# Unread TensorE products in the waits of a fused vision-transformer kernel, with a new list of steps

## The chip, the cores and the metric

The kernel runs on one core of one Trainium2 chip. The metric is the device time of one execution in microseconds. Five engines take part, each with a program of its own and semaphores between them: PE (TensorE, matrix products; PEld is its loading of weights), DVE (VectorE), ACT (ScalarE), POOL (GpSimd) and SP (SyncE, which here only issues DMAs).

## The reference

Two images of 3x64x64 pixels become 256 tokens each, 32 text tokens are appended (288 tokens of width 192), and two attention layers and two expert layers follow, each after a layernorm and each added to what it got.

```
h = concat([tokens(x), txt])                 # pixels gathered along a Hilbert curve, three patch sizes, one projection
h = h + taylor_attention(layernorm(h))       # 12 heads, weights 1 + s + s^2/2, causal
h = h + one_of_3_experts(layernorm(h))       # per image: softmax of the mean token, the best expert
h = h + topk_attention(layernorm(h))         # 12 heads, each row keeps its scores >= its 115th largest, softmax
h = h + two_of_8_experts(layernorm(h))       # per token: gelu(x @ down) @ up, weighted, then a layernorm
```

All products are float32.

## The kernel before, in words

Tokens lie on the 128 partitions in three pieces (128, 128 and 32). Image 0 and image 1 go through the layers a little apart, so that one fills the waits of the other.

One string, `PLAN`, is the list of steps. A word is a step with its numbers: `qk.0.1.2` is layer 0, image 1, block 2 of the products for queries and keys; `tile.2.3.5` is batch 2, round 3, tile 5. Each engine walks the same list in this order and issues its own instructions of each step (on PE the loop is `for name, *args in ORDER`), so the order on every engine is fixed by hand; a wait of one instruction holds up all that stands behind it on its engine.

- `image` (PE: `image`, `pick_pixels`, `turn_pixels`, `levels`, `fuse`, L821 to L887) makes the tokens. It stands first and its order is not in the list. DVE's `tokens_out` (L1270) adds a bias and stores the tokens; before the first layernorm DVE waits for the weights of both attention layers to land (`loaded(dve, "att0")`, `loaded(dve, "att1")`), which SP issues only after POOL's gathered pixels have landed.
- `stats`, `norm`, `turn` are a layernorm and a transposition (PE L894, copies to SBUF by ACT L667 and DVE L1323).
- `qk` (L917), `v` and `proj` (L928), `scores0` (L950), `weigh0`, `values0` (L967), `y_copy`, `y_norm` (L977), `turn_att` are the attention layers.
- `up0` (L1000), `down0` (L1014, L1015), `gate0`, `add0` are the first expert layer.
- The top-115 attention works in six batches (two images, three groups of four heads), of nine tiles of 128 rows each. `part` makes the scores (L1040, L1032), `spread1` (L1051, L1052) their spread. Rounds 1 to 3 count how many scores lie above a guess (ACT L737, some on DVE L1476) and POOL draws the bracket in (L553 to L569); round 4 marks, subtracts (POOL L602) and takes the eight next values (DVE L1498). `pick` and `found` (PE L1088, one product that sums the hits) end it: DVE's `check` branches on that sum before round 5, in which ACT takes exponentials (L708), DVE masks (L1531), PE transposes (L1060), ACT copies (L716) and PE multiplies with the values (`values1`, L1079). The batches overlap: while one is in round 5, the next is in rounds 3 and 4.
- `gate1`, `logits1`, `z` (L1111), `up1` (L1127), `add1` (DVE L1587), `finish` are the second expert layer and the last layernorm.

PSUM has eight banks. Banks 0 to 4 are a ring: `plan_banks` numbers all uses in the order of the list, use n gets bank n modulo 5, `bank(...)` waits until the use five before it has been emptied, `full` and `filled` hand the bank on. Bank 5 holds the first attention's output and bank 6 the second's (`y_bank`). Bank 7 and a piece of bank 5 are `token_out`: image 1's `down0` and image 0's `up1` write there, not in the ring, so that each `up1.0.e` waits for the semaphore `out1_added`, which DVE's `add1.0.(e-1)` raises.

Of the kernel before, what the change touches and what calls it, by code (L numbers as in the profile page):

```python
# [37 lines left out]
P = 128  # L38
IMG, TXT = 256, 32
# [3 lines left out]
D = 192  # L43
# [24 lines left out]
RING = 5  # L68
# [5 lines left out]
LAG = 3  # L74

# [37 lines left out]
turn.2.0 turn_att.0.1 proj.0.1 stats.1.1 norm.1.1 qk.1.0.0-5 enter.0.0 token_sum.1.1 route0.1 turn.1.1 part.0.0.4 spread1.0 part.0.4.4 part.0.8.1
v.1.0 leave.0.0 enter.1.0 part.1.0.4 part.1.4.4 part.1.8.1 leave.1.0 enter.0.1 tile.0.1.0-6 up0.1.0-5 down0.1.0-2 tile.0.1.7-8 leave.0.1 enter.0.2
tile.0.2.0-2 enter.1.1 tile.0.2.3-8 leave.0.2 tile.1.1.0-8 leave.1.1 enter.0.3 tile.0.3.0-8 leave.0.3 enter.2.0 part.2.0.4 gate0.1 add0.1 stats.2.1
enter.1.2 tile.1.2.0-3 part.2.4.4 part.2.8.1 leave.2.0 tile.1.2.4-8 leave.1.2 norm.2.1 turn.2.1 qk.1.1.0-2 enter.0.4 tile.0.4.0-4 enter.1.3
tile.1.3.0-2 enter.2.1 tile.2.1.0-1 qk.1.1.3-5 enter.3.0 v.1.1 tile.2.1.2-8 leave.2.1 tile.1.3.3-7 part.3.0.4 part.3.4.4 part.3.8.1 enter.2.2
tile.2.2.0-2 tile.0.4.5-6 spread1.1 leave.3.0 tile.1.3.8 leave.1.3 tile.0.4.7 enter.4.0 part.4.0.4 part.4.4.4 tile.2.2.3-8 leave.2.2 enter.3.1
tile.3.1.0-4 tile.0.4.8 next8.0.7-8 pick.0 found.0 hits.0 enter.0.5 tile.0.5.0 enter.1.4 tile.1.4.0-1 tile.0.5.1-2 tile.1.4.2-3 tile.0.5.3-5
tile.1.4.4-5 tile.0.5.6-8 drain.0.9-11 leave.0.5 y_copy.1.0.0 enter.2.3 tile.1.4.6-8 next8.1.7-8 pick.1 found.1 hits.1 enter.1.5 tile.1.5.0  # L120
tile.2.3.0-5 part.4.8.1 leave.4.0 enter.5.0 part.5.0.4 part.5.4.4 part.5.8.1 leave.5.0 tile.3.1.5-8 leave.3.1 enter.4.1 tile.4.1.0-3 tile.1.5.1-2
tile.2.3.6-8 leave.2.3 tile.4.1.4-7 tile.1.5.3-8 drain.1.9 enter.2.4 tile.2.4.0-4 tile.4.1.8 leave.4.1 enter.5.1 tile.5.1.0-8 leave.5.1 drain.1.10-11
enter.3.2 tile.3.2.0 tile.2.4.5-6 y_norm.1.0.0 tile.2.4.7 leave.1.5 y_copy.1.0.1 y_norm.1.0.1 tile.3.2.1-8 tile.2.4.8 leave.3.2 enter.3.3 tile.3.3.0-8
leave.3.3 enter.4.2 tile.4.2.0-2 next8.2.7-8 pick.2 found.2 hits.2 enter.2.5 tile.2.5.0-2 enter.3.4 tile.3.4.0-2 tile.2.5.3-7 tile.3.4.3-4 tile.2.5.8
drain.2.9 tile.3.4.5-8 next8.3.7 tile.4.2.3-7 drain.2.10-11 leave.2.5 y_copy.1.0.2 y_norm.1.0.2 tile.4.2.8 leave.4.2 enter.5.2 tile.5.2.0-1 enter.4.3
tile.4.3.0-3 next8.3.8 pick.3 found.3 hits.3 enter.3.5 tile.3.5.0 turn_att.1.0 proj.1.0 stats.3.0 tile.5.2.2-6 tile.4.3.4-5 tile.3.5.1-2 tile.4.3.6-8
tile.3.5.3-6 leave.4.3 enter.4.4 tile.3.5.7-8 drain.3.9 tile.4.4.0 norm.3.0 tile.5.2.7-8 leave.5.2 drain.3.10 tile.4.4.1-2 turn.3.0 gate1.0 z.0.0-3
enter.5.3 tile.4.4.3-8 next8.4.7-8 pick.4 found.4 hits.4 drain.3.11 leave.3.5 enter.4.5 tile.4.5.0 logits1.0 route1.0 up1.0.0 add1.0.0 tile.4.5.1
y_copy.1.1.0 y_norm.1.1.0 up1.0.1 tile.5.3.0-8 leave.5.3 tile.4.5.2 add1.0.1 tile.4.5.3 up1.0.2 add1.0.2 tile.4.5.4-8 drain.4.9-11 leave.4.5
y_copy.1.1.1 enter.5.4 tile.5.4.0-7 up1.0.3 add1.0.3 z.0.4-7 tile.5.4.8 next8.5.7-8 pick.5 found.5 up1.0.4 hits.5 enter.5.5 tile.5.5.0-8 drain.5.9-11  # L130
leave.5.5 add1.0.4 y_norm.1.1.1 y_copy.1.1.2 y_norm.1.1.2 turn_att.1.1 proj.1.1 stats.3.1 up1.0.5 add1.0.5 up1.0.6 norm.3.1 turn.3.1 gate1.1 add1.0.6
up1.0.7 add1.0.7 finish.0 z.1.0-3 logits1.1 route1.1 up1.1.0 add1.1.0 up1.1.1 add1.1.1 up1.1.2 add1.1.2 up1.1.3 add1.1.3 z.1.4-7 up1.1.4 add1.1.4
up1.1.5 add1.1.5 up1.1.6 add1.1.6 up1.1.7 add1.1.7 finish.1
# [44 lines left out]
def plan_banks():  # L178

    keys = []  # L180
    for name, *args in ORDER:
# [9 lines left out]
        elif (name, args[0]) == ("up1", 1):  # L191
# [14 lines left out]
def fusion_program(nc, a, out):  # L206
# [3 lines left out]
    with ctx:  # L210
# [165 lines left out]
        token_out = [banks[:, 7, 0:2 * D], banks[0:TXT, 5, 0:D]]  # L376
# [426 lines left out]
        def _(pe):  # L803
            def bank(*key):

                k, n = USES[key]
                if n:
                    pe.wait_ge(bank_free[k], n)
                return banks[:, k, :]
# [15 lines left out]
            def image():  # L825
# [3 lines left out]
                pe.wait_ge(sem("ident"), 2)  # L829
                pe.wait_ge(sem("seq1_ready"), 1)  # L830
# [172 lines left out]
            def down0(b, c):  # L1003
# [8 lines left out]
                p = token_out[part] if b else bank("down0", b, part)  # L1012
# [101 lines left out]
            def up1(b, e):  # L1114
# [82 lines left out]
        def _(dve):  # L1197
# [601 lines left out]
```

## Time and profile before

| | |
|---|---|
| three runs | 404.26, 404.29 and 401.15 us, median 404.26 |
| the profiled execution | 400.94 us |
| its span, first to last instruction | 399.0 us |
| TensorE clock granted over the span | 0.822 of full |

The profile is of one execution. Times in it count from the first instruction. TensorE has two clock levels, 1.2 and 2.4 GHz; 0.50 in a row is the lower one throughout. A float32 product stands in the trace as two MATMUL rows, a transposition as one, so the counts behind the x are twice the products of the code except for transpositions. A row's duration goes from an instruction's start to its modelled end; in a stream the next one starts earlier than that.

### The profile page before, as it was taken

The numbers are of one execution on the slowest core, as the hardware profiler recorded it, in microseconds if no ns is written. First come the engines' busy times: TensorE is split into PE (matmuls) and PEld (weight loads), VectorE is DVE, ScalarE is ACT, GpSimd is POOL, SyncE is SP. The second block draws the span as 40 slices with busy tenths as digits, with TensorE's granted clock in tenths as the row PEclk, the third lists the DMA queues.
The fourth block names the chain that finished last, engine by engine and source line by source line (L and its number), as shares of the span: only waits on it lengthen the run. The fifth ranks groups of instructions, "written<-read, shape, count | busy, mean of one in ns | idle before, by whom it ended". The sixth has DMA issues, their size and how long they took to land.

```text
span 399.0 us, 6395 instructions
## 1 busy us (share of the span) xinstructions
PE 297.4 (75%) x1998; PEld 216.5 (54%) x1998; DVE 249.9 (63%) x863; ACT 195.8 (49%) x526; POOL 122.5 (31%) x292
## 2 busy tenths in 40 slices
PE   2889787979979998489475730536887898699992
PEld 2764465757657765267253520424565675468771
DVE  5952537445156453788898796684887795564425
ACT  3121045138013169656657785768757659035120
POOL 6780200100016023574532664350560330120001
PEclk9955599988998699596558565585799999999998
DMA  6337000040000400000000000056000000000000
GB/s 209 59 83 179 0 0 3 0 118 3 2 0 2 120 0 2 2 0 2 1 0 2 2 2 1 0 164 155 0 2 0 3 1 2 2 0 24 0 0 22
DMA packets 9305, 11.64 MB, mean 29 GB/s; under 512 B 2980, under 2 KB 7414, under 8 KB 9270
## 3 DMA queue, kind: packets, MB, share of 16 engines
q1 hardware_dynamic: 8758, 11.00, 10.2%
q0 software_dynamic: 512, 0.22, 0.4%
q8 instruction: 16, 0.26, 0.3%
q14 instruction: 19, 0.16, 0.1%
HBM read 10.77 MB, written 0.44 MB: 28 GB/s over the span
## 4 chain that ended last, share of the span: by engine, by line
PE 46%; DVE 25%; ACT 10%; issue 9%; POOL 8%; DMA 1%; DVEq 1%; POOLq 0%; SPq 0%; ACTq 0%
PE banks L1127 6%; PE banks L1111 6%; ACT signs L737 5%; PE banks L917 5%; PE banks L928 4%; PE banks L1000 3%; DVE work L1476 3%; DVE below L1498 3%; DVE ps L1531 3%; PE banks L1040 2%; PE banks L950 2%; ACT sq L687 2%; PE banks L1014 2%; DVE score_store L1456 1%; PE banks L894 1%
## 5 line engine op out<-in xcount | busy, mean ns | idle before, releaser
L737 ACT ACTIVATE signs<-score_store,bracket 128x288 bf16<-128x288 f32 x138 | 71.7, 522 | 26.1 <-DVE bracket L1469 15.8
L593 POOL TENSOR_SCALAR var<-moments 128x3 f32<-128x3 f32 x10 | 3.0, 297 | 158.2 <-DVE moments L1289 158.1
L1060 PE MATMUL banks<-ident,ps 128*128 128x128 f32 x162 | 34.8, 362 | 18.6 <-DVE ps L1531 18.5
L602 POOL TENSOR_TENSOR work<-score_store,work 128x288 f32<-128x288 f32 x36 | 27.2, 762 | 44.4 <-DVE work L1476 44.0
L1060 PEld LDWEIGHTS banks<-ident,ps 128*128 128x128 f32 x162 | 23.8, 182 | 30.1 <-DVE ps L1531 26.6
L1127 PE MATMUL banks<-score_store,zT 128*128 128x192 f32 (+1 forms) x192 | 36.6, 335 | 2.4 <-DVE xhat L1587 2.4
L1531 DVE SCALAR_TENSOR_TENSOR ps<-score_store,thr,es 128x288 f32<-128x288 f32 x54 | 27.9, 539 | 16.1 <-ACT es L708 13.3
L716 ACT ACTIVATE psT<-banks 128x384 f32<-128x384 f32 x54 | 25.8, 487 | 20.1 <-PE banks L1060 19.9
L1127 PEld LDWEIGHTS banks<-score_store,zT 128*128 128x128 f32 (+1 forms) x192 | 26.2, 163 | 10.9 <-issue 8.6
L1111 PE MATMUL banks<-xT,score_store 128*128 128x288 f32 x128 | 32.0, 408 | 0.0
L917 PE MATMUL banks<-xT,w_qk 128*128 128x288 f32 x96 | 27.9, 451 | 1.7 <-DVE xT L1323 1.7
L1587 DVE SCALAR_TENSOR_TENSOR xhat<-banks,w,xhat 128x192 f32<-128x192 f32 (+1 forms) x48 | 17.0, 407 | 17.9 <-PE banks L1127 17.7
L1476 DVE TENSOR_SCALAR_CACHE_REDUCE work<-score_store,bracket 128x288 f32<-128x288 f32 x54 | 27.2, 510 | 1.5
L756 ACT ACTIVATE zT<-banks,b_z 128x288 f32<-128x288 f32 x32 | 16.0, 501 | 24.6 <-PE banks L1111 24.6
L1111 PEld LDWEIGHTS banks<-xT,score_store 128*128 128x128 f32 x128 | 24.1, 190 | 7.3 <-issue 0.9
L708 ACT ACTIVATE es<-score_store,nbias 128x288 f32<-128x288 f32 x54 | 27.8, 528 | 0.0
L1498 DVE MAX8 below<-work 128x8 f32<-128x288 f32 x54 | 24.2, 455 | 3.8 <-POOL work L602 3.7
L737 ACT ACTIVATION_READ_ACCUMULATOR signs<-score_store,bracket 128x1 f32 x138 | 25.9, 188 | 0.0
L917 PEld LDWEIGHTS banks<-xT,w_qk 128*128 128x128 f32 x96 | 20.0, 213 | 8.8 <-issue 3.1
L1456 DVE TENSOR_SCALAR_CACHE_REDUCE score_store<-banks 128x289 f32<-128x289 f32 x54 | 21.2, 453 | 3.7 <-PE banks L1040 2.1
L1040 PE MATMUL banks<-keys,queries 32*128 32x289 f32 x96 | 18.5, 597 | 3.3 <-DVE score_store L1456 2.0
L687 ACT ACTIVATE sq<-banks,ones_col 128x480 f32<-128x480 f32 x24 | 13.9, 661 | 10.3 <-PE banks L950 10.3
(209 smaller groups left out, 586.5 us busy)
## 6 DMA issues: line engine op xcount, KB each, us to landing
score_store<-in_w_z SPq DMA_DIRECT2D x8, 192.0 KB, 5.2
score_store<-in_w_u SPq DMA_DIRECT2D x8, 192.0 KB, 6.9
w_qk<-in_w_qk SPq DMA_DIRECT2D x2, 576.0 KB, 5.3
score_store<-in_w_up SPq DMA_DIRECT2D x4, 288.0 KB, 3.9
score_store<-in_w_dn SPq DMA_DIRECT2D x2, 576.0 KB
score_store<-in_rows SPq DMA_DIRECT2D x1, 640.0 KB, 6.0
score_store<-in_rows SPq DMA_DIRECT2D x2, 256.0 KB, 2.8
score_store<-in_rows SPq DMA_DIRECT2D x1, 512.0 KB, 4.3
```

The costliest lines, as they stand in the source:

```text
L602: pool.tensor_tensor(w, scores[:, i // NG, (i % NG) * GT + t, 0:T], w, ALU.subtract).then_inc(sem("pool_subs"), 1)
L708: act.activation(es[:, n % PR, :], scores[:, b, at, 0:T], ACT.Exp, scale=1.0 / TINY, bias=nbias[:, b, at:at + 1]).then_inc(sem("es_ready"), 1)
L716: out_of(act.activation(psT[:, n % PTR, :], p[:, 0:TP], ACT.Copy), "pt", i, t)
L737: act.activation(signs[:, n % 2, :], scores[:, b, at, 0:T], ACT.Sign, scale=-1.0, bias=bracket[:, b, 0, 0, at:at + 1], accum_out=bracket[: ...
L917: mm = pe.matmul(p[:, 0:T], w_qk[i][:, kc, j, :], xT[:, b, kc, 0:T], start=(kc == 0), stop=(kc == 1))
L1040: mm = pe.matmul(p[:, 0:T + 1], queries[r:r + 32, b, g, at:at + P], keys[r:r + 32, b, g, 0:T + 1], start=True, stop=True, tile_position=(r ...
L1060: mm = pe.transpose(p[:, kc * P:(kc + 1) * P], ps[:, n % PR, kc * P:(kc + 1) * P], ident[:])
L1111: mm = pe.matmul(p[:, 0:T], w_z[:, e, kc, f * P:(f + 1) * P], xT[:, b, kc, 0:T], start=(kc == 0), stop=(kc == 1))
L1127: mm = pe.matmul(p[0:m, at:at + D], zT[:, n % ZG, f, c * P:c * P + m], w_u[:, e, f, :], start=(f == 0), stop=(f == 1))
L1476: return dve.tensor_scalar(marks, tile_row(i, t), bracket[:, b, 0, 0, at:at + 1], -AIM, ALU.is_ge, ALU.add, accum_out=bracket[:, b, 0, 1, ...
L1498: step(dve.max(below[:, (i % NG) * GT + t, 0:8], work[:, n % WORK, :]))
L1531: dve.scalar_tensor_tensor(ps[:, n % PR, 0:T], tile_row(i, t), thr[:, i // NG, at:at + 1], es[:, n % PR, :], ALU.is_ge, ALU.mult).then_inc ...
```

## The change

Three things.

1. A helper `unread` on PE issues products of the identity with itself, 128x128 by 128x128, into columns 384 to 511 of bank 7, which nobody reads. They wait for nothing of their own once the identity is there. `image` gets 3, 3, 1, 3, 1 and 9 of them at six places; 97 words `spare.N` in the list issue three each (N only tells the words apart). That is 20 + 291 = 311 products.
2. Image 0's `up1` takes two uses of the ring for each expert, as image 1's does already; the semaphores `out1_ready` and `out1_added` go. Image 1's `down0` keeps a place of its own, now in bank 6 and the piece of bank 5 (`down_out`). Bank 6 is also the second attention's output, so the first `values1` waits for `down_added`.
3. The list is written anew. All engines walk the new list.

```diff
-RING = 5
+RING_BANKS = (0, 1, 2, 3, 4)
+RING = len(RING_BANKS)
+UNREAD = 3
 PLAN = """
-image stats.0.0 norm.0.0 stats.0.1 turn.0.0 norm.0.1 qk.0.0.0-5 scores0.0.0 v.0.0 scores0.0.1 weigh0.0.0 turn.0.1 values0.0.0 y_copy.0.0.0 weigh0.0.1
+image stats.0.0 norm.0.0 stats.0.1 turn.0.0 norm.0.1 spare.2 qk.0.0.0-5 scores0.0.0 v.0.0 weigh0.0.0 turn.0.1 scores0.0.1 weigh0.0.1 spare.0
...
-        elif (name, args[0]) == ("up1", 1):
+        elif name == "up1":
             keys += [(name, *args, part) for part in range(2)]
...
-        token_out = [banks[:, 7, 0:2 * D], banks[0:TXT, 5, 0:D]]
+        down_out = [banks[:, 6, 0:2 * D], banks[0:TXT, 5, 0:D]]
...
+            def unread(count):
+
+                for _ in range(count):
+                    pe.matmul(banks[:, 7, 2 * D:2 * D + P], ident[:], ident[:], start=True, stop=True)
...
                 pe.wait_ge(sem("ident"), 2)
+                unread(3)
                 pe.wait_ge(sem("seq1_ready"), 1)
...
                 turn_pixels(0)
+                unread(3)
                 emptied(pe, "o1")
                 emptied(pe, "o2")
                 levels(0)
+                unread(1)
                 fuse(0)
                 turn_pixels(1)
+                unread(3)
                 levels(1)
+                unread(1)
                 fuse(1)
+                unread(9)
                 pe.wait_ge(sem("pads_set"), 7)
...
             def values1(i, first, count):
                 b, g = divmod(i, NG)
                 if g == 0 and first == 0:
                     for part in range(2):
                         emptied(pe, "v", 1, b, part)
+                    if b == 0:
+                        pe.wait_ge(sem("down_added"), 2)
...
             def up1(b, e):
-                if b == 0:
-                    pe.wait_ge(*((sem("out1_added"), 2 * e) if e else (sem("down_added"), 2)))
                 for part in range(2):
-                    p = bank("up1", b, e, part) if b else token_out[part]
+                    p = bank("up1", b, e, part)
...
-                    if b:
-                        full(mm, "up1", b, e, part)
-                    else:
-                        mm.then_inc(sem("out1_ready"), 1)
+                    full(mm, "up1", b, e, part)
...
+                elif name == "spare":
+                    unread(UNREAD)
```

The rows below are of PE's program. The changed kernel has other line numbers: L877 is the unread product, L902 and L903 are L886 and L887, L910 is L894, L933 is L917, L944 is L928, L993 is L977, L1076 is L1060, L1097 is L1079, L1106 is L1088, L1142 is L1127, L1113 is L1095, L1129 is L1111.

First, the end of `image`, the first transposition after it and the products for queries and keys, before:

```order
L886 MATMUL banks<-score_store 128x192
L887 MATMUL banks<-score_store 128x192
L886 MATMUL banks<-score_store 128x192
L887 MATMUL banks<-score_store 128x192
L894 MATMUL banks<-ident,xhat 96x128 x6
L917 MATMUL banks<-xT,w_qk 128x288 x12
```

and after:

```order
L877 MATMUL banks<-ident 128x128
L902 MATMUL banks<-score_store 128x192
L903 MATMUL banks<-score_store 128x192
L902 MATMUL banks<-score_store 128x192
L903 MATMUL banks<-score_store 128x192
L877 MATMUL banks<-ident 128x128 x9
L910 MATMUL banks<-ident,xhat 96x128 x6
L877 MATMUL banks<-ident 128x128 x3
L933 MATMUL banks<-xT,w_qk 128x288 x12
```

One unread product comes before the four products of `fuse(1)`, nine behind them and three behind the transposition.

Second, the stretch in the middle of the top-115 attention around the product that sums batch 2's hits, before:

```order
L1079 MATMUL banks<-psT,vals 32x32 x12
L977 MATMUL banks<-ident,y_sb 128x128 x6
L1088 MATMUL banks<-ones_col,hits 1x1
L1060 MATMUL banks<-ident,ps 128x128 x18
L1079 MATMUL banks<-psT,vals 32x128 x12
```

and after:

```order
L877 MATMUL banks<-ident 128x128 x12
L1097 MATMUL banks<-psT,vals 32x32 x12
L993 MATMUL banks<-ident,y_sb 128x128 x3
L877 MATMUL banks<-ident 128x128 x6
L993 MATMUL banks<-ident,y_sb 128x128 x3
L877 MATMUL banks<-ident 128x128 x24
L1106 MATMUL banks<-ones_col,hits 1x1
L877 MATMUL banks<-ident 128x128 x15
L1076 MATMUL banks<-ident,ps 128x128 x12
L877 MATMUL banks<-ident 128x128 x3
L1076 MATMUL banks<-ident,ps 128x128 x6
L1097 MATMUL banks<-psT,vals 32x128 x12
```

Sixty unread products now stand among these rows; the others keep their order.

Third, the last projection (L928, L944), the transposition behind it and image 0's last experts, before:

```order
L928 MATMUL banks<-w_o,attT 32x192 x2
L1127 MATMUL banks<-score_store,zT 128x192 x4
L1127 MATMUL banks<-score_store,zT 32x192 x2
L1127 MATMUL banks<-score_store,zT 128x192 x4
L1127 MATMUL banks<-score_store,zT 32x192 x2
L894 MATMUL banks<-ident,xhat 96x128 x6
L1095 MATMUL banks<-xT,w_g 96x288 x2
L1127 MATMUL banks<-score_store,zT 128x192 x4
L1127 MATMUL banks<-score_store,zT 32x192 x2
L1111 MATMUL banks<-xT,score_store 128x288 x16
```

and after:

```order
L944 MATMUL banks<-w_o,attT 32x192 x2
L1142 MATMUL banks<-score_store,zT 128x192 x4
L1142 MATMUL banks<-score_store,zT 32x192 x2
L1142 MATMUL banks<-score_store,zT 128x192 x4
L1142 MATMUL banks<-score_store,zT 32x192 x2
L910 MATMUL banks<-ident,xhat 96x128 x6
L877 MATMUL banks<-ident 128x128 x6
L1113 MATMUL banks<-xT,w_g 96x288 x2
L1129 MATMUL banks<-xT,score_store 128x288 x16
```

Before, an expert of image 0 stands between the gate's product and image 1's block of 16 products; after, none does, and six unread products stand ahead of the gate. The two experts after the projection are `up1.0.5` and `up1.0.6` before, `up1.0.6` and `up1.0.7` after.

## Rows read from the trace of the kernel before

**Rows 1.** The page: busy time of each engine, and TensorE's clock in 40 slices.
```profile
PE 297.4 (75%) x1998; PEld 216.5 (54%) x1998; DVE 249.9 (63%) x863; ACT 195.8 (49%) x526; POOL 122.5 (31%) x292
...
PEclk9955599988998699596558565585799999999998
```
**Rows 2.** Busy time by stretch: length, each engine's busy time (instructions), clock, DMA share, GB/s.
```profile
21.40:48.70 27.30, 23.18 (x98) 14.29 (x97) 11.33 (x37) 4.38 (x14) 10.31 (x19) 0.50 0.38 95
48.70:86.20 37.50, 30.64 (x291) 23.36 (x289) 19.08 (x55) 13.10 (x28) 1.11 (x2) 1.00 0.04 10
86.20:93.00 6.80, 5.62 (x69) 4.39 (x72) 4.56 (x8) 4.07 (x8) 0.00 (x0) 0.50 0.41 127
...
127.20:137.40 10.20, 10.20 (x45) 7.95 (x44) 4.80 (x24) 0.76 (x3) 1.19 (x2) 0.50 0.40 118
...
150.00:290.00 140.00, 82.68 (x585) 57.60 (x583) 104.69 (x392) 100.65 (x327) 66.22 (x191) 0.66 0.09 23
```
**Rows 3.** The same for the five stretches at the lower clock between 161 and 284.
```profile
sum 95.60, PE 53.75 PEld 38.07 DVE 70.44 ACT 64.30 POOL 43.70; mean PE 10.75 PEld 7.61 DVE 14.09 ACT 12.86 POOL 8.74
```
**Rows 4.** What PE waited for from 150 to 290: total, times, longest.
```profile
PE banks L1088 <- DVE hits L1508: 21.4, 4, 10.7
PE banks L1060 <- DVE ps L1531: 15.8, 11, 3.0
```
**Rows 5.** The chain that ended last, 181 to 278, PE's longest pieces: start, length.
```profile
181.53 2.08 PE banks L1040 x5
...
188.08 0.44 PE banks L1052 x2
...
216.66 2.46 PE banks L1040 x8
219.12 1.28 PE banks L1032 x2
...
256.18 2.18 PE banks L1060 x9
...
259.80 0.74 PE banks L1060 x3
...
273.39 4.33 PE banks L928 x12
```
**Rows 6.** PE's timeline: groups of 128-column transpositions, start, length, [wait before].
```profile
251.80 2.18 PE L1060 MATMUL banks<-ident,ps 128*128 128x128 f32 x9 [3.01 <-DVE ps L1531]
...
338.02 0.55 PE L1060 MATMUL banks<-ident,ps 128*128 128x128 f32 x3 [0.25 <-DVE ps L1531]
...
351.25 0.86 PE L894 MATMUL banks<-ident,xhat 128*96 128x128 f32 x6
```
**Rows 7.** The chain that ended last, 22 to 53.
```profile
22.32 3.57 PE banks L851 x32
...
38.83 0.94 PE banks L886 x2
...
42.67 1.50 PE banks L894 x6
...
45.01 7.87 PE banks L917 x24
```
**Rows 8.** DVE's timeline, two rows of the image stage: start, length, [wait before].
```profile
36.75 0.17 DVE L1637 TENSOR_SCALAR b_q<-b_qk 128x3 f32<-128x3 f32 x1 [2.96 <-DMA own_rows<-in_own_rows]
...
38.87 0.36 DVE L1270 TENSOR_TENSOR resid<-banks,score_store 128x192 f32<-128x192 f32 x1 [1.32 <-PE banks L887]
```
**Rows 9.** The chain that ended last, 349 to 364.
```profile
349.01 2.31 PE banks L1127 x12
351.32 0.81 PE banks L894 x6
...
354.14 2.07 PE banks L1127 x12
356.21 7.96 PE banks L1111 x32
```

More of the change, by code:

```diff
@@ L113 @@
[L113 to L132, printed above, removed]
@@ new lines @@
+y_norm.0.1.1 down0.0.0 gate0.0 y_copy.0.1.2 y_norm.0.1.2 down0.0.1-2 add0.0 stats.2.0 turn_att.0.1 norm.2.0 proj.0.1 turn.2.0 spare.10 stats.1.1
+norm.1.1 qk.1.0.0-5 token_sum.1.1 turn.1.1 route0.1 enter.0.0 v.1.0 part.0.0.4 spread1.0 part.0.4.4 part.0.8.1 spare.8 leave.0.0 enter.1.0 part.1.0.4
+part.1.4.4 part.1.8.1 leave.1.0 enter.2.0 enter.0.1 tile.0.1.0-6 up0.1.0-5 spare.82 tile.0.1.7-8 leave.0.1 enter.0.2 tile.0.2.0-8 leave.0.2 gate0.1
+part.2.0.4 enter.1.1 tile.1.1.0-8 leave.1.1 enter.0.3 down0.1.0-2 add0.1 stats.2.1 part.2.4.4 spare.67 spare.32 tile.0.3.0-8 leave.0.3 enter.1.2
@@ new lines @@
+spare.39 spare.19 tile.1.2.0-3 norm.2.1 part.2.8.1 enter.0.4 spare.16 spare.28 tile.1.2.4 spare.5 spare.18 turn.2.1 spare.86 leave.2.0 tile.0.4.0-2
+enter.2.1 tile.1.2.5-8 leave.1.2 tile.2.1.0 tile.0.4.3-4 qk.1.1.0-5 tile.0.4.5 enter.1.3 spare.83 tile.2.1.1 v.1.1 tile.0.4.6 spare.1 tile.0.4.7
+spare.36 spare.49 spare.85 spare.37 tile.2.1.2-4 spare.11 tile.2.1.5-8 leave.2.1 tile.1.3.0-7 tile.0.4.8 enter.3.0 part.3.0.4 spread1.1 enter.2.2
+tile.2.2.0 spare.80 spare.24 next8.0.7-8 pick.0 spare.94 part.3.4.4 part.3.8.1 spare.21 found.0 hits.0 spare.46 tile.1.3.8 leave.1.3 enter.0.5
@@ new lines @@
+tile.0.5.0 leave.3.0 enter.4.0 part.4.0.4 spare.25 spare.52 spare.89 tile.0.5.1 spare.42 tile.2.2.1-8 leave.2.2 tile.0.5.2-3 enter.1.4 tile.1.4.0-1
+tile.0.5.4 spare.14 spare.38 tile.0.5.5-6 tile.1.4.2 enter.3.1 spare.91 tile.1.4.3 tile.0.5.7-8 spare.57 spare.60 tile.3.1.0 spare.44 enter.2.3
+spare.84 tile.1.4.4-8 tile.3.1.1-3 drain.0.9-11 leave.0.5 y_copy.1.0.0 part.4.4.4 spare.12 part.4.8.1 leave.4.0 spare.55 spare.20 spare.92 spare.13
+next8.1.7-8 pick.1 found.1 hits.1 enter.1.5 tile.1.5.0 tile.2.3.0 enter.5.0 part.5.0.4 spare.90 spare.15 spare.31 tile.1.5.1 tile.3.1.4-8 leave.3.1
@@ new lines @@
+spare.51 enter.4.2 spare.47 spare.30 spare.65 tile.5.1.7-8 leave.5.1 hits.2 enter.2.5 tile.2.5.0-2 enter.3.4 tile.2.5.3-4 tile.3.4.0-1 spare.17
+tile.2.5.5-6 spare.93 tile.4.2.0-1 tile.3.4.2-3 tile.2.5.7-8 drain.2.9 tile.3.4.4-8 spare.70 spare.95 tile.4.2.2-4 drain.2.10-11 leave.2.5
+y_copy.1.0.2 y_norm.1.0.2 spare.22 spare.41 tile.4.2.5-6 spare.54 tile.4.2.7-8 leave.4.2 enter.5.2 tile.5.2.0-8 leave.5.2 spare.73 spare.77
+next8.3.7-8 pick.3 found.3 hits.3 turn_att.1.0 enter.4.3 tile.4.3.0 enter.3.5 spare.50 spare.96 spare.71 tile.3.5.0 tile.4.3.1-3 proj.1.0 stats.3.0
@@ new lines @@
+spare.66 tile.3.5.1 spare.56 spare.23 spare.34 tile.4.3.4-8 leave.4.3 tile.3.5.2 norm.3.0 tile.3.5.3 spare.72 tile.3.5.4-8 enter.5.3 enter.4.4
+tile.4.4.0 turn.3.0 drain.3.9-11 leave.3.5 y_copy.1.1.0 tile.5.3.0-3 tile.4.4.1-5 gate1.0 z.0.0-3 tile.4.4.6-8 next8.4.7-8 pick.4 found.4 hits.4
+enter.4.5 y_norm.1.1.0 logits1.0 spare.59 tile.4.5.0-1 tile.5.3.4-8 leave.5.3 tile.4.5.2 route1.0 up1.0.0 add1.0.0 up1.0.1 add1.0.1 up1.0.2
+tile.4.5.3-4 enter.5.4 tile.5.4.0 add1.0.2 up1.0.3 tile.4.5.5-6 tile.5.4.1-2 add1.0.3 tile.4.5.7-8 drain.4.9-11 leave.4.5 y_copy.1.1.1 z.0.4-6
@@ new lines @@
+tile.5.4.3-8 next8.5.7-8 pick.5 found.5 hits.5 enter.5.5 tile.5.5.0 z.0.7 up1.0.4 add1.0.4 tile.5.5.1-4 spare.48 tile.5.5.5-8 y_norm.1.1.1
+drain.5.9-11 leave.5.5 spare.40 y_copy.1.1.2 y_norm.1.1.2 up1.0.5 add1.0.5 turn_att.1.1 proj.1.1 stats.3.1 norm.3.1 up1.0.6 add1.0.6 up1.0.7 add1.0.7
+turn.3.1 spare.63 spare.79 finish.0 gate1.1 z.1.0-3 logits1.1 route1.1 up1.1.0 add1.1.0 up1.1.1 add1.1.1 up1.1.2 add1.1.2 up1.1.3 add1.1.3 z.1.4-7
+up1.1.4 add1.1.4 up1.1.5 add1.1.5 up1.1.6 add1.1.6 up1.1.7 add1.1.7 finish.1
@@ L1011, in down0 @@
                 part, m, at = c // 2, SIZES[c], D * (c % 2)
-                p = token_out[part] if b else bank("down0", b, part)
+                p = down_out[part] if b else bank("down0", b, part)
                 for f in range(NF):
@@ L1590, in add_expert1 @@
                 for part in range(2):
-                    if b:
-                        p = filled(dve, "up1", b, e, part)
-                    else:
-                        dve.wait_ge(sem("out1_ready"), 2 * e + part + 1)
-                        p = token_out[part]
+                    p = filled(dve, "up1", b, e, part)
                     if part == 0:
@@ L1598, in add_expert1 @@
                     ins = add(1 + part, p)
[L1599 to L1602 removed]
+                    out_of(ins, "up1", b, e, part)
             def sums_there(b, e):
[L1606 to L1610 removed]
+                emptied(dve, "up1", b, e, 0)
+                emptied(dve, "up1", b, e, 1)
             def finish(b):
```

32 lines of the change are left out of this document (11 added, 21 removed).

## The prediction, made before the changed kernel was run

> **What bounds the kernel now.** I read the page first. PE is the busiest engine, 297.4 us of 399.0, and the row of its clock holds six dips to half [rows 1]. So the next view is the busy time by stretch, cut where the clock changes [rows 2]. It shows two kinds of half-clock stretch. From 21.4 to 48.7, from 86.2 to 93.0 and from 127.2 to 137.4 PE is busy most of the time and still runs at 1.2 GHz. From 150 to 290, the middle of the top-115 attention, no engine is full (DVE 104.69 of 140 us, ACT 100.65, PE 82.68), and the mean clock is 0.66. Five stretches there, 95.6 us together, lie at 1.2 GHz, and PE is busy for 53.75 us of them [rows 3]. The waits say what PE did there: 21.4 us in four waits for the hits of a batch, one of 10.7 us, and 15.8 us for masked tiles [rows 4].
>
> A slow PE costs time only where the chain that ended last runs through it. In the half-clock part of the middle that is four places [rows 5]: 181.53 to 188.52 (7.0 us, scores and spread), 216.66 to 220.40 (3.7 us, scores), 256.18 to 260.54 (4.4 us, transpositions and values) and 273.39 to 277.72 (4.3 us, a projection). Together 19.4 us. In the image stage the chain is almost all PE from 22.3 to 40.7, and again in the 7.87 us of queries and keys [rows 7].
>
> **The price of an unread product.** No row of before shows one; rows of the same 128 columns do. Nine transpositions at 1.2 GHz took 2.18 us, six at 2.4 GHz 0.86 us and three 0.55 us [rows 6]. From three to six is 0.31 us, about 0.11 each in a stream at full clock. At half clock it is twice that, 0.21, and nine times 0.21 with a tail of 0.3 gives the 2.18 of the row. A product is two MATMUL rows, so it takes 0.22 us at full clock and 0.43 at half; a `spare` of three takes 0.65 or 1.3, and alone in a wait 0.86, as the six of the row. All 311 add 68 us to PE at full clock and 134 at half.
>
> **Image stage.** Three products fit before the first transposition, in a wait of about their length, and the clock should then outlast the 3.57 us product group L851 and halve it: 1.7 us won. After that I expect the clock to fall all the same, since these stretches show that a busy PE is not enough: 23.18 of 27.30 us busy, and 0.50 throughout [rows 2]. At half clock the next eight products cost 3.4 us, of which about 1.1 lie in waits for ACT. So `fuse(1)` ends 0.6 us later. The nine behind it take 3.9 us and end about 2 us after the transposition's input is there; but they run densely, which should bring the clock up sooner: the transposition then takes 0.86 instead of 1.50 us [rows 6, 7], and queries and keys 6.0 instead of 7.87, by the 0.249 us per row of L1111 at full clock (7.96 over 32) times 24 rows [rows 7, 9]. Sum: 0.6 + 2.0 - 0.6 - 1.9, about 0. If the clock holds all the way, a DMA takes PE's place: DVE waits until 36.75 for the second layer's weights before it may make the statistics, and the add that now starts at 38.87 [rows 8] could start about 1.4 us earlier, no more. With the 2.5 us of the last two terms that is -3.9. If the clock does not rise even after the nine, it is +3. I take 0.
>
> **First attention and expert, 48.7 to 127.** PE stands idle 6.9 us of the 37.5 before 86.2 [rows 2]. The new list spreads image 1's blocks of `qk.0.1` over these waits, where before five of them stood in one row behind `proj.0.0`; five `spare`s (3.3 us) stand around 80 to 93. Kept warm, the 5.62 us of PE in the stretch from 86.2 take 2.8 less. What is late next is DVE's and ACT's work on the scores. I take -3.5, between 0 and -6 (all 2.8, and 3.2 of the 6.9).
>
> **127 to 137.** PE is the whole stretch, 10.2 us at half clock. At best it loses 5.1, at worst nothing. `v.1.0` now stands ahead of the scores, which fills the approach with wide products, but the spread's products (one to four columns) follow at once and the only `spare` is behind them. I take -3.
>
> **The middle.** 83 of the 97 `spare`s stand here. At full clock PE's own work is 82.68 - 53.75/2 = 55.8 us and theirs 83 x 0.65 = 54: 110 of 140 us, so they fit, and they replace waits that were 57 us in the sum. The 19.4 us of chain halve to 9.7. Against that, PE takes its instructions in order: a product that stands where no wait is any more delays what is behind it, a mask or copy waits for that, and with 83 places a few will miss. I take 2.7 us off and get -7. If the new list also closes waits of the other engines, PE's 110 us leave room down to some 126, -14; if the misses win, +10. The wait for `down_added` ahead of the first `values1` costs nothing: image 1's first expert is done before batch 0's round 5.
>
> The Trainium skill, page "TensorEngine Tiling (Array Packing)", section "Key Properties", says that a change of tiling mode drains the engine, which speaks against wide products between tiled ones. By the order of the changed program three places have tiled products on both sides of an unread group, six more changes; at the page's word that is a cost with no number on it, under 1 us by any transposition's length here, and the sum stays.
>
> **290 to 399.** Image 0's eight `up1` no longer wait for one bank, but they share the ring with transposed tiles; I count that 0 (-2 to +2). At the end two experts run between the projection and the last transposition, in the time DVE and POOL need for the layernorm, and none between gate and `z.1.0`. Before, the transposition stood behind `up1.0.6`, which ended at 351.32, and `up1.0.7` held up `z.1.0` by 2.07 us [rows 9]. The six unread products take 1.3 us while DVE, which now has two adds ahead of its copy, is late anyway. I take the 2.1 of `up1.0.7`, between 0 and -4.
>
> **Sum.** 0 - 3.5 - 3 - 7 + 0 - 2.1 = -15.6 us on the profiled execution's 400.94 us: 385.3. The median of the runs is 404.26, 0.8% above that execution; in the same ratio this is 388.5, and I say 388.
>
> **Rivals.** *PE becomes the bound (slower).* If identity products don't hold the clock in the middle, each `spare` takes 1.3 us. PE's work there is 110 us times (1 + h), h being the share at half clock; it reaches the 140 us of before at h = 0.27. Before, h was 95.6/140 = 0.68. At h = 0.5 it is 165 us, 25 more; with -8.6 of the other terms that is 417, or 421 as a median. For it: nothing in the rows shows what such a product does to the clock. Against it: the clock was full wherever wide products ran densely, as from 290 on. Chance 0.13.
>
> *The middle stays as long as it is (no change).* Its chain is mostly DVE, ACT and POOL, and a faster PE only waits longer, while the image stage comes out at +3 and the 127 stretch at 0. Then 3 - 3.5 + 0 + 0 - 2.1 = -2.6, 398, or 402 as a median. For it: DVE and ACT are busier than PE in the middle [rows 2], and PE has 57 us of waits there. Against it: 19.4 us of that chain are PE's [rows 5]. Chance 0.14. The Trainium skill, page "Perfetto Trace Analysis", section "Identifying Performance Opportunities", says that a kernel generally improves with its most-contended engine; in the middle that is DVE, and by that rule this rival would hold.
>
> *The list does more than the clock.* All terms at their good ends: -3.9 - 6 - 5.1 - 14 - 2 - 4 = -35, 366, or 369. I give 0.15 to anything under 378.
>
> The forecast itself, 378 to 399, has 0.58.
>
> **How the numbers follow.** A measurement of this kernel tells about 1% from no change, 4 us. Forecast and third rival are faster, 0.73; the second rival 0.14; the first 0.13. The range from 374 to 406 leaves out the better half of the third rival and most of the first.
>
> **What would show it.** Right: the clock above 0.9 on average from 150 to 290, the unread rows near 0.11 us apart, the waits for hits and masked tiles down from 37 us to under 15, the pieces of rows 5 at half length, `z.1.0` starting about 8 us after the last projection instead of 10. In the image stage, `fuse` still at half clock, or else DVE waiting for own_rows longer than 2.96 us. Wrong: half clock between the `spare`s; PE over 90% busy in the middle with DVE waiting for it; or PE's waits in the middle as long as before.

## The result: 376.9 us, 6.6% less

Five runs of the changed kernel took 374.4 to 381.31 us, median 376.9; beside them the kernel before had a median of 404.29. The ratio is 0.934, with a 95% interval from 0.928 to 0.940. The forecast was 388, its range 374 to 406. Ratios and intervals leave out the executions that are over 1.5% longer than the quickest of their kernel and ran at a lower clock, the medians count all, and the profiled execution, 381.31 us, is one of the longer ones (clock 0.954; 0.967 to 0.973 in the three quickest). A dip to half clock lies in it from 129.8 to 140.0 us. Its stages are compared with the profiled 400.94 us of before.

The page after, the rows that answer to [rows 1]: busy time of each engine and the clock in 40 slices.

```profile
PE 334.7 (88%) x2620; PEld 269.0 (71%) x2620; DVE 248.0 (65%) x863; ACT 198.0 (52%) x528; POOL 124.2 (33%) x292
...
PEclk9999899989978869999999999999998998999997
```

PE has 622 rows more, two for each of the 311 products, and the sixes and fives of the clock's row are nearly gone. The other engines did what they did before.

Stretches that answer to those of [rows 2] (the first is the image stage's at full clock), and the middle cut at its own ends, 131.8 (first sign on ACT, L742) and 270.8 (first `gate1.0` on PE, L1113); in before these are 137.8 and 290.3.

```profile
10.30:41.00 30.70, 23.70 (x172) 18.35 (x170) 17.39 (x47) 5.87 (x15) 18.35 (x26) 1.00 0.42 103
48.70:86.20 37.50, 34.42 (x342) 27.71 (x344) 19.72 (x54) 16.48 (x33) 1.11 (x2) 0.95 0.05 11
...
131.80:270.80 139.00, 126.52 (x1149) 106.05 (x1145) 109.57 (x420) 108.86 (x351) 71.00 (x207) 0.97 0.09 24
150.00:290.00 140.00, 126.53 (x1159) 107.29 (x1158) 118.66 (x447) 109.18 (x344) 74.87 (x207) 0.99 0.09 24
```

The middle of the kernel before, in the same view:

```profile
137.80:290.30 152.50, 94.03 (x638) 65.43 (x637) 111.60 (x424) 109.94 (x352) 69.59 (x205) 0.69 0.08 22
```

In the middle the clock is 0.97 instead of 0.69, PE is busy for 91% of it, and DVE and ACT do the same work in 139.0 instead of 152.5 us.

By stage (starts of `qk.1.0`, first sign, `gate1.0`, last projection, end of the last `up1`, in the two profiles):

| stage | forecast | measured |
|---|---|---|
| image, to the end of `qk.0.0` (52.87, now 50.20) | 0 | -2.7 |
| to `qk.1.0` (118.62, now 114.32) | -3.5 | -1.6 |
| to the first sign (137.79, now 131.81) | -3 | -1.7 |
| middle, to `gate1.0` (290.32, now 270.84) | -7 | -13.5 |
| to the last projection (343.78, now 326.39) | 0 | +2.1 |
| to the end of `up1` (391.75, now 372.26) | -2.1 | -2.1 |
| sum | -15.6 | -19.5 |

PE's timeline at the end, from the last projection to `z.1.0-3`, shows two experts in one stretch between projection and transposition and none behind the gate. Before, two stood there as well, the second of them after a wait (it is the one in [rows 9]), and a third behind the gate.

```profile
326.39 2.31 PE L944 MATMUL banks<-w_o,attT 96*128 96x192 f32 x12 [0.69 <-ACT attT L672]
328.63 4.60 PE L1142 MATMUL banks<-score_store,zT 128*128 128x192 f32 x24
333.16 0.98 PE L910 MATMUL banks<-ident,xhat 128*96 128x128 f32 x6
333.98 1.50 PE L877 MATMUL banks<-ident 128*128 128x128 f32 x12
335.74 1.18 PE L1113 MATMUL banks<-xT,w_g 128*96 128x288 f32 x4 [0.25 <-DVE xT L1337]
336.76 7.92 PE L1129 MATMUL banks<-xT,score_store 128*128 128x288 f32 x32
```

From the end of the projection, 328.70, to `z.1.0` it is 8.06 us, 10.05 before. The twelve unread rows end at 335.48, before the copy of DVE for which the gate waits until 335.74.

### The profile page after: what moved, and what is told of

Its sections match the earlier page's. It is cut to its first block and busy times, and to the rows that moved or that the text cites. A ratio compares the mean times of both kernels' runs of the same rounds, so it can differ in the third digit from the quotient of the medians.

```text
span 379.5 us, 7646 instructions
## 1 busy us (share of the span) xinstructions
PE 334.7 (88%) x2620; PEld 269.0 (71%) x2620; DVE 248.0 (65%) x863; ACT 198.0 (52%) x528; POOL 124.2 (33%) x292
## 3 DMA queue, kind: packets, MB, share of 16 engines
q1 hardware_dynamic: 8758, 11.00, 10.4%
## 5 line engine op out<-in xcount | busy, mean ns | idle before, releaser
L877 PE MATMUL banks<-ident 128*128 128x128 f32 x622 | 83.6, 287 | 0.0
L742 ACT ACTIVATE signs<-score_store,bracket 128x288 bf16<-128x288 f32 x138 | 71.7, 522 | 20.1 <-DVE bracket L1483 13.3
L877 PEld LDWEIGHTS banks<-ident 128*128 128x128 f32 x622 | 77.5, 199 | 4.9 <-issue 3.8
L1142 PE MATMUL banks<-score_store,zT 128*128 128x192 f32 (+1 forms) x192 | 36.9, 338 | 0.0
L1076 PE MATMUL banks<-ident,ps 128*128 128x128 f32 x162 | 27.8, 299 | 9.7 <-DVE ps L1545 9.7
L1142 PEld LDWEIGHTS banks<-score_store,zT 128*128 128x128 f32 (+1 forms) x192 | 27.0, 167 | 8.6 <-issue 6.7
L1129 PE MATMUL banks<-xT,score_store 128*128 128x288 f32 x128 | 32.2, 408 | 0.0
L1076 PEld LDWEIGHTS banks<-ident,ps 128*128 128x128 f32 x162 | 18.8, 149 | 16.5 <-DVE ps L1545 14.1
L1129 PEld LDWEIGHTS banks<-xT,score_store 128*128 128x128 f32 x128 | 24.1, 190 | 6.8 <-issue 0.3
L933 PE MATMUL banks<-xT,w_qk 128*128 128x288 f32 x96 | 26.0, 424 | 0.6 <-DVE xT L1337 0.6
L742 ACT ACTIVATION_READ_ACCUMULATOR signs<-score_store,bracket 128x1 f32 x138 | 26.0, 188 | 0.0
L933 PEld LDWEIGHTS banks<-xT,w_qk 128*128 128x128 f32 x96 | 18.6, 201 | 5.6 <-issue 0.8
```

Source lines behind the costliest of these rows:

```text
L742: act.activation(signs[:, n % 2, :], scores[:, b, at, 0:T], ACT.Sign, scale=-1.0, bias=bracket[:, b, 0, 0, at:at + 1], accum_out=bracket[: ...
L877: pe.matmul(banks[:, 7, 2 * D:2 * D + P], ident[:], ident[:], start=True, stop=True)
L933: mm = pe.matmul(p[:, 0:T], w_qk[i][:, kc, j, :], xT[:, b, kc, 0:T], start=(kc == 0), stop=(kc == 1))
L1076: mm = pe.transpose(p[:, kc * P:(kc + 1) * P], ps[:, n % PR, kc * P:(kc + 1) * P], ident[:])
L1129: mm = pe.matmul(p[:, 0:T], w_z[:, e, kc, f * P:(f + 1) * P], xT[:, b, kc, 0:T], start=(kc == 0), stop=(kc == 1))
L1142: mm = pe.matmul(p[0:m, at:at + D], zT[:, n % ZG, f, c * P:c * P + m], w_u[:, e, f, :], start=(f == 0), stop=(f == 1))
```

## The experiments

Twelve further kernels ran. The unread products are no part of the output, so a kernel without them computes the same. This table has the median, the ratio to the kernel before with its interval, and from each profile the length of the middle (first sign to `gate1.0`) with its clock.

| kernel | us | ratio | middle, clock |
|---|---|---|---|
| before | 404.29 | 1 | 152.5, 0.69 |
| old list, ring | 404.98 | 1.010 (1.008 to 1.013) | 152.5, 0.69 |
| old list, ring, products in its waits | 398.74 | 0.994 (0.990 to 0.998) | 150.8, 0.94 |
| new list in front, no products | 397.62 | 0.988 (0.977 to 0.998) | 148.7, 0.66 |
| new list behind, no products | 390.34 | 0.965 (0.956 to 0.975) | 142.4, 0.69 |
| new list, no products | 383.98 | none | 142.1, 0.66 |
| changed, without the image's 20 | 379.56 | 0.950 (0.942 to 0.959) | 134.8, 1.00 |
| changed, one product a place | 378.55 | 0.937 (0.928 to 0.946) | 138.1, 0.83 |
| changed | 376.9 | 0.934 (0.928 to 0.940) | 139.0, 0.97 |
| changed, transposes | 376.95 | 0.931 (0.922 to 0.941) | 136.3, 1.00 |
| changed, five a place | 411.01 | 1.021 (1.013 to 1.029) | 165.3, 0.99 |
| changed, later wait | 370.5 | 0.919 (0.912 to 0.927) | 136.4, 1.00 |
| the same, two a place | 370.06 | 0.911 (0.904 to 0.918) | 140.7, 0.91 |
| later wait, no products | 384.48 | 0.944 (0.937 to 0.952) | 142.0, 0.66 |

For the new list without products no interval is on record; beside it the kernel before had a median of 404.93.

### The new list alone

All calls of `unread` and all words `spare` are taken out of the changed kernel.

```diff
-image stats.0.0 norm.0.0 stats.0.1 turn.0.0 norm.0.1 spare.2 qk.0.0.0-5 scores0.0.0 v.0.0 weigh0.0.0 turn.0.1 scores0.0.1 weigh0.0.1 spare.0
+image stats.0.0 norm.0.0 stats.0.1 turn.0.0 norm.0.1 qk.0.0.0-5 scores0.0.0 v.0.0 weigh0.0.0 turn.0.1 scores0.0.1 weigh0.0.1 values0.0.0 qk.0.1.0
...
-                unread(3)
```

> The changed kernel with its new list and the ring for image 0's experts, without any of the 311 unread products. Clock theory (the gain is PE's clock, the list only makes room): mean granted clock back to 0.80 to 0.86 and a ratio to before of 0.98 to 1.01. List theory (the new order gives most of it): ratio 0.94 to 0.96, with the same low clock.

Measured: 383.98 us, 21 of the 27 us or so that the whole change gives, at a clock as low as before. The page and the middle of this kernel:

```profile
PEclk9965599987999679687556585655799999999998
```
```profile
131.80:273.90 142.10, 96.25 (x649) 66.48 (x646) 109.81 (x422) 108.58 (x351) 71.58 (x208) 0.66 0.09 23
```

The middle's fives and sixes are there as in [rows 1], and the middle is still 10.4 us shorter than before. So most of the gain is the new list, here with the ring.

### Without the products of the image stage

```diff
-                unread(3)
...
-                unread(9)
```

> The changed kernel without the 20 unread products of the image stage; the 97 words of the list stay. By the prediction's term for this stage (0) the ratio stays at 0.934. By the changed kernel's trace (full clock from 10.3 to 41 us, DVE waiting 7.1 us for own_rows) the stage loses the clock again: first block of queries and keys about 2.5 us later, ratio 0.938 to 0.945.

Measured: 379.56 us, and a ratio of 0.950, above both expectations. The two intervals just miss each other. By the medians the 20 products are worth 2.7 us, by the ratios some 6; the profiles show 1.8 of it, since the first queries and keys end at 51.99 here and at 50.20 in the changed kernel. The middle of this profile has full clock throughout and takes 134.8 us, 4.2 less than in the changed kernel's profile, whose middle begins at half clock (to 140.0).

### The old list, with the ring, and with products in its waits

The list of before, in which only `add1.0.4` had to move up ahead of `enter.5.5`, since the ring's banks must come free; then the same with the image's 20 products and 89 words `spare`, placed in PE's waits of over 0.65 us as the profile of before shows them.

```diff
-leave.5.5 add1.0.4 y_norm.1.1.1 y_copy.1.1.2 y_norm.1.1.2 turn_att.1.1 proj.1.1 stats.3.1 up1.0.5 add1.0.5 up1.0.6 norm.3.1 turn.3.1 gate1.1 add1.0.6
+y_copy.1.1.1 enter.5.4 tile.5.4.0-7 up1.0.3 add1.0.3 z.0.4-7 tile.5.4.8 next8.5.7-8 pick.5 found.5 up1.0.4 hits.5 add1.0.4 enter.5.5 tile.5.5.0-8
```

> The list of before (one word, add1.0.4, moved up next to its up1 so that the ring does not block) with image 0's expert outputs in the ring and no unread product. The ring alone: both theories 0.99 to 1.01. If the ring itself were what helps at the end, 0.98 or less, with the time from z.1.0 to the end unchanged and the part from 300 to 356 us shorter.

> The list of before (add1.0.4 moved as in a3), the 20 unread products of the image stage, and 89 words of three unread products each put where PE waited over 0.65 us in the trace of before, one word for each 0.7 us of wait. Clock theory: mean clock over 0.93 and a ratio of 0.94 to 0.96, most of the change's gain. List theory: clock as high, ratio 0.98 or more. If unread products in the wrong places delay PE (nothing moved them when the waits shrank), over 1.0.

Measured: 404.98 and 398.74 us. The ring, with the one moved add, costs about 1%. The clock, nearly full for the whole program, gives 6.2 us on the old list, and of these hardly any in the middle:

```profile
131.60:282.40 150.80, 128.73 (x1054) 104.27 (x1052) 111.66 (x424) 109.64 (x352) 69.69 (x205) 0.94 0.09 22
```

The middle is 1.7 us shorter than before, at 0.94 instead of 0.69. DVE's waits show a part of the reason. First the kernel before, then this kernel, then the new list without products, each in its middle (total, times, longest):

```profile
DVE diff L1465 <- POOL diff L569: 14.5, 5, 7.6
```
```profile
DVE diff L1493 <- POOL diff L588: 14.5, 5, 7.6
```
```profile
DVE diff L1467 <- POOL diff L568: 10.4, 6, 4.6
```

This is DVE's wait for POOL's bracket. A fast PE leaves it as it is; the new list takes 4.1 us off it, of the 10.4 by which its middle is shorter, and the rest lies in smaller pieces. What the 89 words themselves cost in the old list is not separated from what the clock gave: from `gate1.0` to the last projection this kernel takes 59.2 us, the old list with the ring alone 55.9.

The two changes add. By the medians the new list takes 21.0 us off without products (404.98 to 383.98) and 21.8 with them (398.74 to 376.9), and the products take 6.2 off the old list and 7.1 off the new.

### One half of the new list

Both lists have issued the same steps when they come to `leave.1.0`, so they can be joined there. Without products, first the new list in front and the old behind, then the old in front and the new behind. This diff is the second one's joint, against the changed kernel: up to `leave.1.0` the old order, with `v.1.0` behind the scores, and from there the new one, with `enter.2.0` next.

```diff
-norm.1.1 qk.1.0.0-5 token_sum.1.1 turn.1.1 route0.1 enter.0.0 v.1.0 part.0.0.4 spread1.0 part.0.4.4 part.0.8.1 spare.8 leave.0.0 enter.1.0 part.1.0.4
-part.1.4.4 part.1.8.1 leave.1.0 enter.2.0 enter.0.1 tile.0.1.0-6 up0.1.0-5 spare.82 tile.0.1.7-8 leave.0.1 enter.0.2 tile.0.2.0-8 leave.0.2 gate0.1
...
+part.0.0.4 spread1.0 part.0.4.4 part.0.8.1 v.1.0 leave.0.0 enter.1.0 part.1.0.4 part.1.4.4 part.1.8.1 leave.1.0 enter.2.0 enter.0.1 tile.0.1.0
```

> The new list as far as the ticket of the tile 1.0 (`leave.1.0`, about 131 us; both lists have issued the same steps by then), the old list from there, the ring of banks, no unread product anywhere. Theory (the list's gain is made in the order of the middle, on DVE, ACT and POOL; the front is a smaller, separate part): the first sign comes 5 to 6 us earlier than with the old list and stays so, the stretch from there to gate1.0 is as long as before (150 to 153 us): 399 us. Rival (the two halves only pay together, since the front decides which buffers are free in the middle): the front's gain is waited away by gate1.0: 404 to 405 us.

> The old list as far as the ticket of the tile 1.0 (about 137 us), the new list without its unread products from there, the ring of banks. Theory: the stretch from the first sign to gate1.0 is 141 to 143 us, as it is with the whole new list without unread products, instead of 152.5: 390 to 394 us, at a clock as low as before (0.66 to 0.70 in the middle). Rival (the halves only pay together): a middle of 150 us, 402 to 405 us. Rival (the gain needs the clock): the same, 402 us or more.

Measured: 397.62 and 390.34 us. Against the 404.98 us of the old list with the ring the front is worth 7.4 us and the rest 14.6, 22.0 together; all of it is 21.0. So the halves pay separately and add up. The rest alone has a middle of 142.4 us at a clock of 0.69, which is the new list's without products, and neither rival holds:

```profile
143.20:285.60 142.40, 95.55 (x663) 65.77 (x661) 111.06 (x425) 108.73 (x351) 71.69 (x208) 0.69 0.09 23
```

The front's own middle, 148.7 us, came out just under the 150 to 153 expected of it. DVE's wait for POOL's bracket goes with the rest: 10.3 us with the rest new, 14.5 with the front new.

### Fewer and more products

```diff
-UNREAD = 3
+UNREAD = 1
```

> The changed kernel with one unread product in each of the 97 places of its list, in place of three (the image stage keeps its 20). PE is rid of 97 times two products of 0.22 us, 43 us, 37 of them in the middle. Theory (their place costs next to nothing, their clock is worth some us): 377 to 382 us, with a clock between 0.85 and 0.94 over the span. Rival (products that stand where no wait is hold up the masks and copies behind them): faster, 371 to 375 us, whatever the clock. Rival (the clock holds with a third of them and their place costs nothing): 0.95 and 376 to 378 us.

> The changed kernel with five unread products in each of the 97 places: 37 us more of PE in the middle (83 places, two products of 0.22 us). In the profile of three, PE was busy for 126.5 of the 139 us there, so only 12.5 us are open. Theory (at three PE is just not the bound, at five it is): the middle grows by 20 to 29 us at full clock, the time is 397 to 407 us, and the waits of DVE and ACT for PE grow by as much. Rival (PE's instructions overlap so far that its busy time says little): 377 to 383 us.

Measured: 378.55 and 411.01 us. With one, the clock in the middle is only 0.83 and the time is the same within the intervals; so three do not stand in the way of much, and the last step of the clock is worth little: the middle is 138.1 us here and 134.8 to 136.4 in the kernels with three and full clock. Five took longer than the 397 to 407 us expected. With five, the middle and what ACT waited for there:

```profile
134.90:300.20 165.30, 159.91 (x1489) 142.93 (x1489) 112.58 (x420) 108.87 (x351) 70.47 (x207) 0.99 0.08 21
```
```profile
ACT psT L721 <- PE banks L1076: 31.2, 15, 8.1
```

PE is busy for 159.9 of 165.3 us, the middle is 26 us longer, and ACT waits 31.2 us for transposed masks where it waited 7.8 with three. At three, PE was 12.5 us from being the bound.

### Transposes in place of products

```diff
-                    pe.matmul(banks[:, 7, 2 * D:2 * D + P], ident[:], ident[:], start=True, stop=True)
+                    for _ in range(2):
+                        pe.transpose(banks[:, 7, 2 * D:2 * D + P], ident[:], ident[:])
```

> The changed kernel with each unread product (identity by identity) replaced by two transposes of the identity; the count of the steps stays. Theory by a page of the notes (transposes do not count as work for the clock): the granted clock is as in the new list without unread products, 0.80 to 0.84 over the span and under 0.75 between 150 and 270 us, and the time 383 to 386 us. Theory that any work of PE holds the clock: 0.95 or more, 375 to 379 us.

Measured: 376.95 us, with the full clock through the whole middle:

```profile
131.20:267.50 136.30, 122.35 (x1154) 101.51 (x1146) 109.53 (x420) 108.64 (x351) 71.18 (x207) 1.00 0.10 25
```

The page that the expectation means is of the Trainium skill, "TensorE: Matmul & The Clock Gate", section "Part 4: PE-mode transpose": it says that a transpose does not count as the engine's work in the same way and leaves the full clock out. This run shows otherwise: 498 rows of transposes kept it as the products did.

### DVE's wait for weights, moved down

```diff
-                    loaded(dve, "att0")
-                    loaded(dve, "att1")
-                    dve.tensor_scalar(b_q[:], b_qk[:, 0:NG], 0.25 * TINY, None, ALU.mult).then_inc(sem("b_q_ready"), 1)
...
                 elif name == "stats":
+                    if tuple(args) == (1, 0):
+                        loaded(dve, "att1")
...
+                    if b == 0 and g == 0:
+                        loaded(dve, "att0")
```

> The changed kernel, but DVE no longer waits for the attention's weights of its first norm before it has written the token rows: the wait for the mask stands at the first `weigh0`, that for the bias of q and k at `stats.1.0`. Theory (at the end of the image stage DVE's 7.1 us wait for the rows' DMA is what sets the start of qk.0.0; its queue has nothing behind it that needs those weights): qk.0.0 starts 3 to 5 us earlier and all that follows with it: 372 to 374 us. Rival (the tokens' turn waits for another thing that is as late, the ACT's or the fuse's): qk.0.0 at 43 to 44 us as now, 376 to 377.5 us. Rival on the other side: the weights come later than the first weigh0, the clock falls in the longer wait of PE: 378 us or more.

> DVE's later wait for the attention's weights (as in the run with three products, 370.5 us) and two unread products in each of the 97 places of the list. Theory (the place of the third product costs nothing, two hold the clock): 369 to 372 us at a clock of 0.94 or more. Rival (fewer products let DVE and ACT go on sooner): 365 to 368 us. Rival (two don't hold the clock): 372 to 377 us at under 0.93.

> The new list and the ring without any unread product, with DVE's later wait for the attention's weights. Theory (the DMA is late only where PE has the full clock in the image stage; at half clock the fuse is as late): qk.0.0 starts near 45 us as in the run without the later wait, DVE waits for the fuse there and for no DMA, 382 to 385 us. Rival (the later wait is worth its 4 to 6 us by itself): qk.0.0 at 40 to 41 us, 377 to 380 us.

Measured: 370.5 us with the products, 370.06 with two in each place, 384.48 without any. So the later wait is worth 6 us beside the full clock (376.9 to 370.5 by the medians, 0.934 to 0.919 by the ratios), which is below the 372 to 374 expected, and nothing clear without it. The reason is read from DVE's timeline of the image stage (start, length, [wait before]). First the changed kernel, then the last of the three:

```profile
36.90 0.17 DVE L1641 TENSOR_SCALAR b_q<-b_qk 128x3 f32<-128x3 f32 x1 [7.10 <-DMA own_rows<-in_own_rows]
```
```profile
38.42 0.36 DVE L1272 TENSOR_TENSOR resid<-banks,score_store 128x192 f32<-128x192 f32 x1 [4.54 <-PE banks L891]
```

With the full clock the fuse is done at 34.1 and DVE waits 7.1 us for a DMA; at half clock it ends as late as 40.3 and DVE waits for it and for no DMA. The first kernel's own profiled execution, 378.55 us, is of the second kind: its clock fell from 28.0 to 45.0 and its `qk.0.0` began at 46.73, not at the 39 to 41 us that was expected; the seven runs lie between 368.88 and 378.55. No profile shows it with the full clock there, so the 6 us rest on the times alone. These two are the fastest kernels of the study; one from the other, their intervals don't tell. The median of the second fits the 369 to 372 of its theory, its ratio of 0.911 the rival that fewer products let DVE and ACT go on sooner; which of them holds stays open.

## Why the prediction was right, and which steps were not

**The middle** is the step that failed: -7, "the 19.4 us of chain halve to 9.7", with 2.7 taken off for misses, and a list that only perhaps closes other waits. Measured was -13.5, of other parts. With the clock at 0.66 the new list, without products, took 10.4 us off. The clock at 0.94 took 1.7 off on the old list; on the new list it took 3.1 (the changed kernel, 0.97) to 7.3 (the run without the image's products, 1.00). So the clock's part was about what I had put down or less, and the list, which I had priced at nothing in the sum, was the larger. The pieces of PE did get shorter, if not by half: where [rows 6] have 2.18 us for nine transpositions, the changed kernel has 1.41.

```profile
187.90 1.41 PE L1076 MATMUL banks<-ident,ps 128*128 128x128 f32 x9 [0.17 <-DVE ps L1545]
```

On the old list most of what PE gave up came back as a wait elsewhere: there the premise of the second rival (the chain is mostly DVE, ACT and POOL, and a fast PE only waits longer) was right, and its result, 402, was wrong, because the list also worked on those engines. The Trainium skill's rule on the most-contended engine, "Perfetto Trace Analysis", "Identifying Performance Opportunities", says that improving a kernel generally means improving that engine, in the middle DVE. This case bears it out in part: a faster PE took 1.7 us off the middle of the old list, but up to 7.3 off that of the new. DVE's busy time in the middle stays 108.9 to 111.7 us in all kernels but the one with five products (112.6), so the middle's length follows the part of it in which DVE stands idle: 40.9 us before, 32.3 with the new list, 29.4 with both. That it is POOL's bracket and DVE's wait for it, of all differences of the order, was read from the waits and not tried alone; this wait covers 4 of the 10.4 us.

**PE's waits.** I looked for under 15 us in place of 37, in the rows that answer to [rows 4]:

```profile
PE banks L1076 <- DVE ps L1545: 6.8, 11, 1.6
PE banks L1106 <- DVE hits L1522: 2.5, 3, 1.6
```

It is 9.3 from 131.8 to 270.8. Right, and beside the point: without products these waits were 27.9 us in a middle only 3.1 longer.

```profile
PE banks L1064 <- DVE ps L1533: 14.0, 15, 3.3
PE banks L1094 <- DVE hits L1510: 13.9, 3, 7.6
```

**The price of a product.** The rows stand about 0.11 us apart in a stream (18 rows in 2.27 us); over the middle, with their tails, 498 rows are busy for 62.3 us, 0.75 for a `spare` of three where I had 0.65.

**The first rival**, PE as the bound, did not come, since the clock held; the run with five products shows that it was near. Half of a sign of being wrong did come: PE was busy for 91% of the middle, where the sum had 110 of 140 us. DVE's waits for PE were 8.5 us there, 10.8 before. What spoke against this rival, "the clock was full wherever wide products ran densely", does not hold even in the kernel before: its queries and keys began at 45.01 and ran in one row at half clock until 48.7 [rows 2, 7].

**Image stage.** "I expect the clock to fall all the same" was wrong: it was full from 10.3 to 41.0. Then the other end of that paragraph held, DVE waiting for own_rows: 36.90 against the 36.75 that was named, at best -3.9, measured -2.7. The rows that answer to [rows 7, 8]:

```profile
33.57 0.59 PE L903 MATMUL banks<-score_store 64*128 64x192 f32 x2
34.09 2.27 PE L877 MATMUL banks<-ident 128*128 128x128 f32 x18
41.40 1.49 PE L910 MATMUL banks<-ident,xhat 128*96 128x128 f32 x6 [5.04 <-issue]
42.68 1.49 PE L877 MATMUL banks<-ident 128*128 128x128 f32 x6
43.96 6.24 PE L933 MATMUL banks<-xT,w_qk 128*128 128x288 f32 x24
```

The nine products were over long before the transposition's input; PE stood still for 5 us, the clock fell at 41.0, and the transposition is as slow as before (1.49 us). Queries and keys took 6.24 us, forecast 6.0.

**48.7 to 137** came to -3.3 where I had -6.5. The profiled execution has half clock for some 17 us there (82.0 to 85.4, 109.3 to 116.1 and from 129.8 on), more than the two terms had counted on.

**290 to the end.** The 2.1 of `up1.0.7` are there, and the wait of 8 us that I named. The +2.1 from `gate1.0` to the last projection is not the price of image 0's `up1` in the ring, which I had put at 0: the new list without products has the ring too and takes 53.2 us there, 53.5 before, both at full clock. The changed kernel's profile, 55.6 us, has half clock there from 283.4 to 286.8 and from 314.1 to 317.5; with one such dip the stage takes 54.3 us (later wait, three products), with some 10 us of them 57.2 (transposes). So the term that failed is the clock, which the sum took as full there; what the three words `spare` of the stage cost beside it is not separated. On the old list the ring and the moved add cost 1% of the time.

**The median.** 385.3 was raised by 0.8% because the median of before lies above its profiled execution. After it is the other way round, which accounts for some 7 of the 11 us between 388 and 376.9. Under 378 the text had given the outcome to its third rival, "the list does more than the clock", at 0.15, and that is what the runs show, though of its terms only the middle came out near its good end. That the time lies in the range is in part luck: the sum lacked the list's 10.4 us in the middle, and what the stages from 48.7 to 137 and from `gate1.0` on fell short of it hid some 5 of them.

## What to carry to other kernels

When a change brings a new order and a new clock at once, price the order by itself: take each engine's idle time in the stretch and ask which of it the order can close. A faster engine helps only where the chain runs through it; here the full clock was worth 1.6% on the old list, and on the new one 2.6% once a wait for weights stood no longer behind it (ratios 0.944 and 0.919). Filler products have an upper end that a profile shows beforehand: PE's busy time plus theirs must stay under the stretch.

## What the runs showed of the hardware

- Transposes of the identity kept the clock as well as products did (1.00 in the middle, 0.66 without either), and a row of theirs costs the same: 498 rows were busy for 60.5 us, 62.3 with products.
- One product in each place, 166 rows in the middle, gave a clock of 0.83 there; three gave 0.97 to 1.00, none 0.66 (all on the new list).
